# The forward loop's v term summed in tiles off the diagonal, beside the first sum

### Which function is being tuned?

```python
def step(S, inp):
    qt, kt, vt, at, gft = inp
    bs1 = jnp.einsum('bhk,bhkv->bhv', kt, S)
    S1 = S + at[..., :, None] * bs1[..., None, :]
    S2 = jnp.exp(gft)[..., None] * S1
    bs2 = jnp.einsum('bhk,bhkv->bhv', kt, S2)
    S3 = S2 + at[..., :, None] * bs2[..., None, :] + kt[..., :, None] * vt[..., None, :]
    o = jnp.einsum('bhk,bhkv->bhv', qt, S3)
    return (S3, o)
out3 = jnp.stack([z, z, o], axis=2).reshape(B, 3 * N, H, HD)
out = out3[:, -N:]
```

### Which lines change?

The v term's matmul is split into two 64 x 64 tiles off the diagonal: partitions 0 to 63 are summed into result partitions 64 to 127 and the reverse. It goes first, beside the two diagonal tiles of the first sum. The other sum, also in two diagonal tiles, waits for the v term's matmuls and adds onto them. Since the v term's result lands in the other half of the partitions, the values it is made from have their two halves of partitions changed over beforehand: stored to DRAM once the backward loop has read them, and loaded back swapped. ScalarE waits for that ahead of the forward loop. `QUADS` is there before: the two halves of the partitions. `s_bout` stands at 64 when the earlier transfers on it are done.

```diff
--- before.py
+++ after.py
@@ -238,6 +238,7 @@
         V, S, G, T = nc.vector, nc.scalar, nc.gpsimd, nc.tensor
         normed = nc.dram_tensor("normed", (B, N, D), F32).ap()
         slots = nc.dram_tensor("slot_rows", ((MIXED.tiles + 1) * P, 2 * D + 1), F32).ap()
+        values = nc.dram_tensor("values", (P, L2 * P), F32).ap().rearrange("p (s x) -> p s x", x=P)
         out_rows = out.rearrange("b n d -> (b n) d")
 
 
@@ -738,6 +739,15 @@
                     sp.dma_start(ch_b[r][vh * B * H:(vh + 1) * B * H].rearrange("l v c i -> l (v c i)"),
                                  scr["b"][r].rearrange("(l v) x -> l (v x)", v=HD)[:, vh * COLS:(vh + 1) * COLS]
                                  ).then_inc(s_bin, 16)
+
+            v_slots = steps[:, L1:, VV, :]
+            for h in (0, 1):
+                sp.wait_ge(s_bp[h], NT + 1)
+            sp.dma_start(values, v_slots).then_inc(s_bout, 16)
+            sp.wait_ge(s_bout, 80)
+            for at in (0, SUB):
+                sp.dma_start(v_slots[at:at + SUB], values[SUB - at:P - at]
+                             ).then_inc(s_bout, 16)
 
             for k in (0, 1):
                 sp.sem_inc(s_ew[k], 16)
@@ -1165,6 +1175,7 @@
                 if ends:
                     copy_y(run, i, -1, 0, i * 16 + 16 * run.base[0])
 
+            act.wait_ge(s_bout, 112)
             v_term(0, 0)
             step(0, True, False)
             for i in range(1, run.n):
@@ -2408,11 +2419,19 @@
             run = RUNS[1]
 
             def forward(i, h):
+                pe.wait_ge(s_vd[h], i + 1)
                 pe.wait_ge(s_prod[h], i + (NT + 1))
-                T.matmul(bank[2 * h + 1], c["block"], work[:, h, 1], start=True, stop=True)
-                T.matmul(bank[2 * h], c["minus"], work[:, h, 0], start=True, stop=False)
-                pe.wait_ge(s_vd[h], i + 1)
-                T.matmul(bank[2 * h], c["block"], vterm[:, h], start=False, stop=True).then_inc(s_red[h], 1)
+                for r in QUADS:
+                    to = P - SUB - r.start
+                    T.matmul(bank[2 * h][to:to + SUB], c["block"][r, r], vterm[r, h], start=True, stop=False,
+                             tile_position=(r.start, to)).then_inc(s_usum[h], 1)
+                    T.matmul(bank[2 * h + 1][r], c["block"][r, r], work[r, h, 1], start=True, stop=True,
+                             tile_position=(r.start, r.start))
+                pe.wait_ge(s_usum[h], NT + 2 * (i + 1))
+                for r in QUADS:
+                    ins = T.matmul(bank[2 * h][r], c["minus"][r, r], work[r, h, 0], start=False, stop=True,
+                                   tile_position=(r.start, r.start))
+                ins.then_inc(s_red[h], 1)
 
             def step(i, begins, ends):
```

### What does the profiler show before the change?

How to read it: one execution, slowest core, us unless ns; L and a number is a source line. 1 busy time by engine, 2 the same in 40 slices (tenths; PEclk the granted TensorE clock), 3 DMA queues, 4 the chain that set the end, 5 groups by cost and what they waited for, 6 DMA issues and landing times.

```text
span 557.4 us, 8082 instructions
## 1 busy us (share of the span) xinstructions
PE 470.6 (84%) x2372; PEld 228.6 (41%) x2372; DVE 469.9 (84%) x810; ACT 269.7 (48%) x566; POOL 384.5 (69%) x391
## 2 busy tenths in 40 slices
PE   7888768888888868679588889889999999978992
PEld 6633323333343322133145546554554435643441
DVE  4989999999999999999878899749999989844751
ACT  4567754455555545432254446553545542842440
POOL 3288797979797879873778633445777676767554
PEclk9799999999999998998799999999999999999997
DMA  6921114930000289000071112330010000124350
GB/s 167 213 70 33 25 47 125 302 89 1 2 0 2 80 240 321 2 0 2 0 217 44 45 46 67 105 81 24 29 30 28 20 0 8 52 84 142 103 137 19
DMA packets 40383, 41.85 MB, mean 75 GB/s; under 512 B 4537, under 2 KB 33591, under 8 KB 39961
## 3 DMA queue, kind: packets, MB, share of 16 engines
q1 hardware_dynamic: 36404, 34.82, 23.1%
q0 software_dynamic: 2896, 6.09, 3.6%
q10 hardware_dynamic: 1040, 0.43, 0.3%
HBM read 23.87 MB, written 17.99 MB: 75 GB/s over the span
## 4 chain that ended last, share of the span: by engine, by line
PE 35%; DVE 32%; POOL 13%; issue 13%; ACT 5%; DMA 2%; POOLq 0%; SPq 0%; DVEq 0%; ACTq 0%
DVE grown L1733 10%; POOL grown L1330 8%; DVE ps L1767 6%; PE ps L2336 5%; PE ps L2339 3%; PE ps L2361 3%; DVE grown L1755 3%; PE ps L2350 2%; PE ps L2256 2%; PE ps L2412 2%; DVE ps L1761 2%; PE ps L2240 2%; PE ps L2415 2%; PE ps L2413 2%; PE ps L2241 2%
## 5 line engine op out<-in xcount | busy, mean ns | idle before, releaser
L1733 DVE TENSOR_TENSOR grown<-ps,steps 128x1536 f32<-128x1536 f32 x64 | 112.0, 1752 | 1.5
L1330 POOL TENSOR_TENSOR grown<-grown 128x512 f32<-128x512 f32 x64 | 80.7, 1268 | 41.0 <-DVE grown L1755 40.9
L2277 PE MATMUL ps<-grown,cst 64*64 64x512 f32 x256 | 72.2, 642 | 40.4 <-DVE grown L1733 40.0
L1073 ACT ACTIVATE uv<-ps 128x512 f32<-128x512 f32 x64 | 38.2, 597 | 92.2 <-DVE grown L1755 90.6
L2296 PE MATMUL ps<-uv,cst 64*64 64x512 f32 x256 | 72.7, 647 | 2.3 <-POOL uv L1209 2.3
L2283 PE MATMUL ps<-grown,cst 64*64 64x512 f32 x256 | 68.5, 613 | 0.0
L1209 POOL TENSOR_TENSOR uv<-uv,steps 128x512 f32<-128x512 f32 x64 | 67.5, 1076 | 0.0
L1418 POOL TENSOR_TENSOR early<-state,qT 128x512 f32<-128x512 f32 x22 | 37.9, 1724 | 30.9 <-DVE state L1747 30.9
L2277 PEld LDWEIGHTS ps<-grown,cst 64*64 64x64 f32 x256 | 13.6, 137 | 82.6 <-DVE grown L1733 80.1
L1767 DVE TENSOR_TENSOR ps<-ps,grown 128x512 f32<-128x512 f32 x60 | 41.6, 694 | 6.1 <-POOL grown L1330 6.1
L1755 DVE TENSOR_TENSOR grown<-ps,steps 128x512 f32<-128x512 f32 x64 | 43.4, 678 | 2.2 <-PE ps L2277 2.1
(11 more groups left out here) (270 smaller groups left out, 1109.6 us busy)
## 6 DMA issues: line engine op xcount, KB each, us to landing
steps<-gate_up_proj SPq DMA_DIRECT2D x1, 4096.0 KB, 15.5
slot_rows<-no_row SPq DMA_DIRECT2D x1, 2570.0 KB, 13.3
xs_others<-zeros SPq DMA_DIRECT2D x1, 2496.0 KB, 10.8
steps<-xs_others SPq DMA_DIRECT2D x19, 128.0 KB, 2.2
ys_others<-e_y SPq DMA_DIRECT2D x19, 128.0 KB, 1.8
steps<-slot_rows SPq DMA_DIRECT2D x9, 257.0 KB, 3.1
early<-chain_m SPq DMA_DIRECT2D x4, 512.0 KB, 6.0
xf<-x SPq DMA_DIRECT2D x4, 495.0 KB
```

Source lines behind the costliest of these rows:

```text
L1073: S.activation(ucopy[:, h], bank[2 * h + 1], ACT.Copy).then_inc(s_uc[h], 1)
L1330: G.tensor_tensor(decayed[:, h], decayed[:, h], work[:, h, 1], ALU.add).then_inc(s_add[h], 1)
L1733: V.tensor_tensor(grown[:, :, h].rearrange("p e (x w) -> p e x w", w=HD), st, per_col(tile, FF, 3, h, HD), ALU.mult).then_inc(s_prod[h], 1)
L2277: ins = T.matmul(bank[2 * h + 1][r], c["block"][r, r], work[r, h, 1], start=True, stop=True, tile_position=(r.start, r.start))
```

### How fast was the old version?

| | |
|---|---|
| time, median of 3 runs | 561.84 us (559.3 to 563.76) |
| profiled execution: time, span | 559.32 us, 557.4 us |
| TensorE (PE) busy | 470.6 us, 84% |
| VectorE (DVE) busy | 469.9 us, 84% |
| ScalarE (ACT) busy | 269.7 us, 48% |
| GpSimd (POOL) busy | 384.5 us, 69% |
| chain that ended last | PE 35%, DVE 32%, POOL 13%, issue 13%, ACT 5%, DMA 2% |

### What was predicted before the run?

With routed tokens both TensorE and VectorE were taken as full, so VectorE's idle time limits the gain; afterwards VectorE waits for GpSimd. 561.84 - 1.2 + 0.4 gave about 561.0 us, range 557.5 to 564.0.

### Faster or slower?

The edit cost 0.94% of the run time.

The changed kernel takes 567.26 us (median of 20 runs, 563.0 to 569.6) against 561.73 us before (20 runs, 559.3 to 564.45): ratio 1.0094, interval 1.0072 to 1.0115. It is slower, by about 5 us. Ratios leave out runs over 1.5% above the fastest of their kernel, which is one run in all, of 570.48 us in the last experiment.

What follows compares the result with a forecast made beforehand.

Steps and rivals of the forecast that it cites:

- The half step of TensorE shrinks from 2.7 to about 2.1 us: Forward loop: three full-width sums of 2.7 us become near 1.9 us in tiles, plus about 0.2 us of wait.
- VectorE lets 0.2 us a step through: Forward steps with routed tokens: VectorE's idle time lets 0.2 us a step through, six steps, 1.2 us faster.
- The steps without routed tokens give nothing: Forward loop after 436 us: no gain, as VectorE waits there for GpSimd's decayed state, not for TensorE.
- The first wait for the v term costs 0.4 us: Start of the forward loop: the first reduction waits for ScalarE's v term, adding 0.4 us by estimate.
- The trip through DRAM is hidden: Values' store and two loads, 0.7 MB each way, fall within SyncE's 28.3 us wait for scattered rows, costing nothing.
- The way that the prediction gave for a slower kernel: Values' small rows overrun SyncE's 28.3 us wait; first routed loads some 7 us late, 568 us; slower by over 1%: 0.06.
- The sum: Whole kernel: 561.84 us less 1.2 gained in the steps plus 0.4 for the first wait, about 561.0 us.

Runs made afterwards that it cites:

- the last experiment: The changed kernel with two idle full-width matmuls before the forward loop's first half step only, none before step 1's second half: 565.47 us, ratio 1.0039 (1.0000 to 1.0078).

### Why was the prediction wrong?

The forecast was 561.0 us, in a range of 557.5 to 564.0. Measured: 567.26 us, ratio 1.0094 (1.0072 to 1.0115).

**The main cause.** TensorE ran at half speed in stretches of the forward loop where the kernel before did not, and the change brought this about. The lighter sums, in 64 x 64 tiles, come right behind idle time of TensorE: 1.80 us at the head of the forward loop, because the first sum now waits for ScalarE's v term, and 1.84 us in the next step. Behind each, the granted clock fell to 0.50 and 0.58 for 3 to 4 us, and matmuls that take 1.07 us took 1.7 to 2.0. The head of the loop, from its first load of routed rows to its first store, grew from 17.68 to 21.08 us. With four useless matmuls put into just these two idle stretches the clock stayed at 1.00 through the head and the kernel took 562.64 us, ratio 1.0013 (0.9985 to 1.0040); with the old order in the first half step alone, 563.33 us, ratio 1.0015 (0.9982 to 1.0048). Most of the loss thus comes from the head of the loop.

Counted on to the fifth store, past both falls, the loop took 52.50 us before, 56.38 with the change and 53.52 with the four useless matmuls: of the 3.88 us lost in these traces 2.86 go with the clock, and the 1.02 left are near what the later start costs alone, 1.32 us in the kernel before with the early wait added. Nor is it a matter of the profiled executions alone: the mean granted clock over all runs is 0.961 with the change (20 runs), 0.968 with the four useless matmuls and 0.969 with the old order (10 runs each), and 0.969 and 0.971 in the kernel before (19 and 31 runs).

What exactly brings a fall is less sure. The kernel before with the early wait alone had the same 1.80 us of idle, full-width sums behind it, full clock and 562.29 us, so idle time alone was not enough there; that it acts together with the thinner stream of tiles fits, but rests on one trace of each. And the same idle time does not always bring it: the change's trace kept 1.00 through 1.62 us of idle ahead of tiled sums at 459.48 us, and in the backward loop 2.01 us ahead of the same tiled sum was followed by 0.58 in one trace and by 1.00 in the other. The Trainium skill, page "TensorE: Matmul & The Clock Gate", section "A second HAM failure mode: psum-queue depth-cycling", tells of a bf16 kernel in which TensorE stands idle for short times between groups of matmuls so often that the clock goes back and forth between its two levels. The trace of the change agrees in that the clock fell behind less than 2 us of idle and rose again, 0.50 from 376.6 to 379.8 us and 1.00 from 381 to 390; the 0.71 to 0.72 us of idle in the later steps with routed tokens left it at 1.00.

Point by point:

- *The half step of TensorE shrinks from 2.7 to about 2.1 us.* Right: 2.18 us, of which the wait between the sums is 0.27 (1.18 against the 0.91 of the backward loop).
- *VectorE lets 0.2 us a step through.* Wrong: 0.00, the step is 8.70 us before and after. VectorE's idle time was not free, and not time spent on TensorE: in the trace before, from 387 to 436 us, its only waits are five for ScalarE's work on the routed tokens, 1.5 us in all. It lay in the shadow of GpSimd's product with the queries. Both timelines, VectorE's lines and then GpSimd's, around the second half's products, before:

```profile
410.15 0.75 DVE L1619 TENSOR_TENSOR e_h<-rk,ps 128x256 f32<-128x256 f32 x2 [0.30 <-ACT rk L1097]
...
410.82 1.29 DVE L1726 TENSOR_TENSOR grown<-state,steps 128x1024 f32<-128x1024 f32 x1
...
412.04 1.22 DVE L1740 TENSOR_TENSOR ps<-ps,steps 128x1024 f32<-128x1024 f32 x1
...
409.93 1.12 POOL L1418 TENSOR_TENSOR early<-state,qT 128x512 f32<-128x512 f32 x1 [1.71 <-DVE state L1747]
...
410.99 3.13 POOL L1209 TENSOR_TENSOR grown<-state,steps 128x512 f32<-128x512 f32 x2
```

and after:

```profile
414.53 0.75 DVE L1630 TENSOR_TENSOR e_h<-rk,ps 128x256 f32<-128x256 f32 x2
...
415.20 1.66 DVE L1737 TENSOR_TENSOR grown<-state,steps 128x1024 f32<-128x1024 f32 x1
...
416.78 1.22 DVE L1751 TENSOR_TENSOR ps<-ps,steps 128x1024 f32<-128x1024 f32 x1
...
414.68 1.12 POOL L1429 TENSOR_TENSOR early<-state,qT 128x512 f32<-128x512 f32 x1 [1.70 <-DVE state L1758]
...
415.74 3.13 POOL L1220 TENSOR_TENSOR grown<-state,steps 128x512 f32<-128x512 f32 x2
```

VectorE comes to the products earlier in its step and is held longer: 1.66 us instead of 1.29. In both kernels they end 1.06 us after GpSimd's product (411.05 to 412.11, 415.80 to 416.86). That product starts when the second half's state is done, 1.12 us; then come the products, 1.06; the first half's three operations, 1.22, 0.69 and 0.69; its products, of which the next operation waits 1.15; and the second half's three again. With the short gaps between them that is a ring of 8.70 us in which VectorE never waits for TensorE. It is read from both traces; no run moved GpSimd's product. The prediction read the bound from busy shares, 48.90 of 49.00 us for TensorE and 46.46 for VectorE, and not from what an earlier reduction would then run into. The Trainium skill, page "SBUF — State Buffer", section "SBUF: two separate sides", says that an operation of VectorE with two SBUF inputs and one of GpSimd that reads SBUF do not run side by side, the one that starts first going through to its end. These rows agree with that: VectorE's products end 1.06 us after GpSimd's, and of GpSimd's two decayed states behind it, 3.13 us together, the one beside them takes 2.08 us instead of 1.09.
- *The steps without routed tokens give nothing.* Right: from the loop's fifth store of routed rows to the last output sum 43.5 us before (427.20 to 470.69), 43.8 after (431.59 to 475.43).
- *The first wait for the v term costs 0.4 us.* Mis-sized: alone it costs 1.30 us at the head, since the first sum starts after 1.80 us of idle time instead of 0.47. The 0.4 came from no row, and the trace before had one: ScalarE's v term for both halves starts there at 374.17 us and takes 2.55, so that half of it is ready some 1.1 us after TensorE's start at 374.32, by estimate from these two. The prediction also saw it as a delay only, not as idle time that the clock answers.
- *The trip through DRAM is hidden.* Right: alone 561.95 us, ratio 1.0001. The way that the prediction gave for a slower kernel, loads of routed rows some 7 us late, did not happen; that its 568 us was close to the time measured is luck.
- *The sum* had no term for TensorE's clock. This is the step that failed most: 2.86 us at the head of the loop, as above. The trace before had 1.00 all through the forward loop, but falls in the backward loop, whose sums were in tiles already (0.52 from 252 to 255 us). That the forward loop kept its clock because TensorE was full is not shown: with the change the steps without routed tokens kept 1.00 at 28.01 of 35.00 us busy.

Open: the trace of the change has two later falls, at 475 to 479 and 516 to 520 us, which cost it 1.34 and 1.66 us. Of the five traces with the tiled sums, three have the first and three the second; the trace with a useless matmul in every step has neither, nor have the three with full-width sums. That fits the thinner stream of the loop for the first, though the idle time right ahead of it is only 0.61 us, and 0.66 us in a trace without the fall; the second lies 40 us behind the loop, with an idle wait of 1.47 us for a load ahead of it (1.17 before), and one trace each doesn't settle whether the change brings it. The four useless matmuls also won more on the median, 4.6 us, than the 2.86 us by which they shorten the loop in the two traces; with intervals of about 1.5 us to either side this is near what the runs can tell.

### What carries over to other kernels?

Work taken off TensorE is only a gain if TensorE's answer is what the step waits for; follow the ring of the step with that answer put earlier, and see which other wait takes its place, here GpSimd's and VectorE's turns at the same operands. If it is not, the freed time turns into idle time, and that can bring the clock down, as here: look at the granted clock stretch by stretch after such a change, above all where a new wait stands at the head of a stage. Filling the idle stretches with useless matmuls is a quick test of that, since it mends the clock and shortens nothing else.

### What was not expected of the hardware?

- Idle stretches of 1.80, 1.84 and 1.96 us ahead of sums in 64 x 64 tiles were followed by half speed for some 3 to 4 us; two of 1.46 and 1.62 us ahead of tiled sums and two of 1.58 and 1.80 us among full-width sums were not. Of two traces with 2.01 us of idle ahead of the same tiled sum of the backward loop, one fell to 0.58 and one kept 1.00.
- The falls came one by one: with the first idle stretch filled and the second left, only the second fall remained in the head (1.97 us for a pair of tiles that takes 1.08).
- VectorE's products, 1.22 us by themselves, took up to 0.44 us longer for coming earlier in the steps with routed tokens, and ended 1.06 us after GpSimd's operation in both kernels.
